# Feed-forward results: from one VectorE instruction per tile to a ScalarE scaling per tile and a GpSimd add per batch

## What was changed

ScalarE gets `scale_down`: it scales each tile's down projection out of PSUM into `result`, behind the tile's SiLUs (and, in a batch's third step, behind the second copy of x), ahead of the normalisation. GpSimd gets `add_residual`, once a batch over all three tiles, between its quantisations of the second and third product. VectorE's `finish` goes. TensorE's next down projection waits for ScalarE's scaling; VectorE waits for it before it writes `down_scale` anew; the store waits for GpSimd's add.

```diff
@@ sync
-                    wait_alone(sp, result_ready, b * TILES + TILES, passed)
+                    wait_alone(sp, result_ready, b + 1, passed)
@@ tensor
             def down(b, t):
                 pe.wait_ge(copied, b * TILES + (t + 1))
                 if t > 0 or later(b):
-                    pe.wait_ge(result_ready, b * TILES + t)
+                    pe.wait_ge(result_scaled, b * TILES + t)
@@ scalar
+            def scale_down(b, t, parity):
+                act.wait_ge(down_ready, b * TILES + (t + 1))
+                if t == 0 and (not isinstance(b, int) or b > 1):
+                    act.wait_ge(saved[parity], (b - parity) * 8)
+                nc.scalar.activation(result[parity][:, t, :], down_ps[0:P, 0:E], ACT.Copy, scale=down_scale[:, t:t + 1])\
+                    .then_inc(result_scaled, 1)
...
                     if t == TILES - 1 and live(it, TURN):
                         copy_x(1, it + TURN, 1 - parity)
+                    if live(fb, 0):
+                        scale_down(fb, ft, parity if t == TILES - 1 else 1 - parity)
                     if live(it, NORM):
                         norm(t, it + NORM)
@@ vector
                 dve.wait_ge(product_amax_ready, b * TILES + (t + 1))
+                if later(b):
+                    dve.wait_ge(result_scaled, b * TILES + (t - 2))
                 nc.vector.reciprocal(product_small[:, 0, col], product_amax[:, col]).then_inc(product_step, 1)
...
-            def finish(b, t, parity):
-                dve.wait_ge(down_ready, b * TILES + (t + 1))
-                if t == 0 and (not isinstance(b, int) or b > 1):
-                    dve.wait_ge(saved[parity], (b - parity) * 8)
-                nc.vector.scalar_tensor_tensor(out=result[parity][:, t, :], in0=down_ps[0:P, 0:E], scalar=down_scale[:, t:t + 1],
-                                               in1=resid_tile(b, t), op0=ALU.mult, op1=ALU.add).then_inc(result_ready, 1)
...
-                    if live(fb, 0):
-                        finish(fb, ft, parity if t == TILES - 1 else 1 - parity)
@@ gpsimd
+            def add_residual(b, parity):
+                wait_alone(pool, result_scaled, b * TILES + TILES, passed)
+                tt(result[parity][:, :, :], result[parity][:, :, :], resid[:, bass.ds(b * TILES, TILES), :], ALU.add)\
+                    .then_inc(result_ready, 1)
...
                 for t in range(TILES):
                     if live(it, GATE):
                         quantise_product(it, t)
+                    if t == 1 and live(it, FINISH):
+                        add_residual(it + FINISH, 1 - parity)
```

More of the change, by code:

```diff
@@ L1069, in feed_forward_stage @@
         down_ready = sem("f_down_ready")
+        result_scaled = sem("f_result_scaled")
         result_ready = sem("f_result_ready")
```

## The computation

```python
def _bitlinear(x, w):
    return jnp.einsum('bsi,oi->bso', _act_quant(x), _weight_quant(w))
gate = jax.nn.silu(_bitlinear(x, w_gate))      # 256 -> 1024
up = _bitlinear(x, w_up)
return _bitlinear(gate * up, w_down)           # 1024 -> 256
...
h = h + _L0_ffn_ref(_layernorm(h, axis=-1), L0_ffn_w_gate, L0_ffn_w_up, L0_ffn_w_down)
```

## Baseline

| before | |
|---|---|
| time, median of 3 | 1864.7 us (1861.3 to 1868.81) |
| the profiled execution: time, span | 1869.32 us, 1867.2 us |
| busy in the whole span | PE 86%, DVE 83%, ACT 72%, POOL 51% |
| busy in 1600 to 1700 us (feed-forward stage) | PE 88.79, DVE 93.48, ACT 73.08, POOL 43.64 us |
| granted TensorE clock in that stretch | 1.00 of full speed |
| POOL add of two operands, 128x375 bf16 (L928) | 973 ns mean |

### Profiler output for the unedited kernel

How to read it: one execution, slowest core, us unless ns; L and a number is a source line. 1 busy time by engine, 2 the same in 40 slices (tenths; PEclk the granted TensorE clock), 3 DMA queues, 4 the chain that set the end, 5 groups by cost and what they waited for, 6 DMA issues and landing times. The chain is left out here.

```text
span 1867.2 us, 38191 instructions
## 1 busy us (share of the span) xinstructions
PE 1606.2 (86%) x10466; PEld 933.9 (50%) x10466; DVE 1550.9 (83%) x3910; ACT 1345.9 (72%) x2701; POOL 961.0 (51%) x1550
## 2 busy tenths in 40 slices
PE   0489999999999999998999989999884888888887
PEld 0244445544444554444555445544432666666665
DVE  5378888888888888888888888888834999999997
ACT  2248877877877777887778787778674676767675
POOL 1335656656655655665665665565422444444443
PEclk9979999999999999999999999999996999999999
DMA  3223333333333333333233333333200010101011
GB/s 141 79 81 94 97 100 80 96 94 87 88 102 90 93 97 81 92 92 103 80 92 98 92 91 101 83 93 95 77 3 34 26 30 27 31 26 31 27 32 34
DMA packets 115013, 139.57 MB, mean 75 GB/s; under 512 B 8581, under 2 KB 101349, under 8 KB 114466
## 3 DMA queue, kind: packets, MB, share of 16 engines
q1 hardware_dynamic: 114978, 139.15, 26.8%
HBM read 68.81 MB, written 70.31 MB: 75 GB/s over the span
## 5 line engine op out<-in xcount | busy, mean ns | idle before, releaser
L717 DVE TENSOR_REDUCE maxima<-maxima_ps 125x1 f32<-125x375 f32 x1536 | 790.5, 541 | 119.7 <-PE maxima_ps L528 113.7
L594 ACT ACTIVATE probs<-scores_ps 125x750 f32<-125x750 f32 x768 | 589.8, 792 | 96.1 <-PE scores_ps L545 93.5
L528 PE MATMUL maxima_ps<-k_stack,q_stack 96*125 96x375 bf16 x1536 | 542.0, 359 | 99.3 <-DVE maxima L717 74.8
L528 PEld LDWEIGHTS maxima_ps<-k_stack,q_stack 96*125 96x125 bf16 x1536 | 208.4, 136 | 481.9 <-DVE maxima L717 357.0
L545 PE MATMUL scores_ps<-q_stack,k_stack 99*125 99x375 bf16 x1536 | 377.8, 328 | 3.0 <-ACT probs L594 1.8
L561 PE MATMUL heads_ps<-probs,values 125*32 125x375 f32 x3072 | 324.7, 495 | 0.0
L545 PEld LDWEIGHTS scores_ps<-q_stack,k_stack 99*125 99x125 bf16 x1536 | 207.4, 138 | 34.0 <-ACT probs L594 7.2
L1321 POOL TENSOR_SCALAR f_product_ints<-f_product,f_product_small 125x1024 f32<-125x1024 f32 x96 | 108.2, 1127 | 213.4 <-DVE f_product_small L1259 209.3
L1123 PE MATMUL gate_up_ps<-f_gu,f_x_ints_t 128*125 128x512 bf16 x768 | 184.1, 382 | 1.0 <-ACT f_x_ints_t L1198 0.6
L1244 DVE SCALAR_TENSOR_TENSOR f_product<-gate_up_ps,f_gate_up_scale,f_silu 125x512 f32<-125x512 f32 x192 | 135.6, 745 | 19.0 <-ACT f_silu L1186 16.6
L1193 ACT ACTIVATE f_product_t<-turned_ps 128x1000 bf16<-128x1000 f32 x96 | 96.0, 1000 | 54.6 <-PE turned_ps L1134 54.6
(11 more groups left out here) (133 smaller groups left out, 2696.4 us busy)
## 6 DMA issues: line engine op xcount, KB each, us to landing
q_stack<-q_scratch SPq DMA_DIRECT2D x64, 562.5 KB, 4.7
q_scratch<-parts SPq DMA_DIRECT2D x64, 281.2 KB, 3.2
k_stack<-k_scratch SPq DMA_DIRECT2D x64, 281.2 KB, 5.2
q_scratch<-parts SPq DMA_DIRECT2D x64, 187.5 KB, 3.8
out<-f_result SPq DMA_DIRECT2D x32, 375.0 KB
k_scratch<-parts SPq DMA_DIRECT2D x32, 281.2 KB, 3.3
x_sb<-x SPq DMA_DIRECT2D x32, 187.5 KB, 4.8
k_scratch<-parts SPq DMA_DIRECT2D x32, 187.5 KB, 3.9
```

The source lines that it names most:

```text
L528: nc.tensor.matmul(maxima_ps[0:P, u % 2, 0:T], q_stack[parity][0:ROWS, head, tile_cols(t)], k_stack[parity][0:ROWS, head // 2, :], start=T ...
L594: nc.scalar.activation(probs[:, n % TILES, 2 * k:2 * k + 2, :], scores_ps[0:P, k, :, 0:T], ACT.Exp, scale=float(D) ** -0.5).then_inc(probs ...
L717: nc.vector.tensor_reduce(maxima[:, t, head:head + 1], maxima_ps[0:P, u % 2, 0:T], axis=AX.X, op=ALU.max)\
```

## A guess before measuring

The prediction took a ring of waits through ScalarE, VectorE and GpSimd, not a single engine, to bound the kernel. Scaling in the ring +14, given back by VectorE -6, tail +2 made +10 us: 1875 us, range 1852 to 1888.

## On the chip

Run time stayed within half a per cent, up by 0.46%.

| | before | after |
|---|---|---|
| time, median of 10 | 1868.03 us | 1875.89 us |
| ratio | | 1.0046 (1.0036 to 1.0057) |
| span of the profiled execution | 1867.2 us | 1876.6 us |
| period of the feed-forward stage | 13.06 and 13.57 us in turn, mean 13.30 | 13.56 and 13.64 in turn, mean 13.62 |
| first to last centring of x in that stage | 404.8 us | 414.0 us |

The kernel became 7.9 us slower. The period is the time from the start of ScalarE's first centring of x (`f_x_centred`) for one batch to the same for the next, averaged over the last 29 of the 31 intervals; the two numbers are those of neighbouring batches. The stage grew by 9.2 us between the first centring and the last; the stretch behind the last centring grew from 40.7 to 43.1 us.

The account below looks back on a forecast made before the run.

Parts of the forecast that it names:

- ring of waits: Feed-forward stage: waits through ScalarE, VectorE and GpSimd set the period of about 13.3 us; no single engine bounds it.
- VectorE was not the bound: Third stage: VectorE, busy 93.48 of 100 us, does not bound; its 46.4 us of results are mostly outside the ring.
- The scaling in the ring: One ScalarE scaling per batch, between second copy of x and squares, adds 0.45 us or more; about +14 over 31 batches.
- The wait for the down projection: Before ScalarE's scaling: down projection ends at 1658.05, after the squares' old start of 1657.97; the scaling ends at about 1658.45.
- Given back by VectorE: VectorE reaches the factor of x ahead of GpSimd's big quantisation; GpSimd's 5.7 us wait for it goes, -6 us.
- The two other scalings and the add: ScalarE's other two scalings fall where it waits anyway; GpSimd's add, 2 us, fits its idle time except behind the last batch.
- The tail: Behind the last batch, GpSimd's add of 768 elements does not fit into idle time: +2 us.
- The most likely class: Whole kernel: slower by over 0.5%, chance 0.50; within 0.5% had 0.32, faster by over 0.5% had 0.18.

## Afterwards

### Why the prediction was right, and where its sizes were off

The forecast was 1875 us, 10 slower; measured were 1875.9, 7.9 slower than the 1868.0 of the kernel before in the same set of runs. That the time itself was hit within 1 us is partly luck: the forecast started from the first median, 1864.7, which lay 3.3 us lower. The steps are judged by the period, the time per batch in the feed-forward stage, read from one centring of x to the next.

**The main cause.** The kernel became slower because ScalarE's scaling of one tile in three was put into a ring of waits that sets the period: copy of the quantised x, squares, copy of the turned product, SiLU, product and largest magnitude on VectorE, quantisation of the product and of x on GpSimd, centring of x, and again the copy. With the scaling between the copy of x and the squares, the squares start 0.92 to 0.93 us behind the copy instead of 0.36. Moving only this scaling to a place behind the next batch's first SiLUs, with the same work on all engines, took the period from 13.62 to 13.07 us and the time from 1875.9 to 1864.3 us. Doubling it added 0.34 us to the mean period, 0.38 without the first and last interval: all of the 0.37 us that one scaling takes from start to start. Doubling the other two scalings of a batch added none.

**VectorE was not the bound, though it was busy 93.48 of 100 us.** This was the prediction's main step, and it held. The change took VectorE down to 77.07, and the time went up. A kernel in which VectorE kept the scaling and only the add went to GpSimd was busy there for 93.55 of 100 us, and at 1864.0 us it was 11.9 us faster than the change. The freed time became waiting: the idle time before VectorE's products went from 19.0 to 66.1 us, 64.9 of it for the SiLU. The Trainium skill, "Perfetto Trace Analysis", section "Optimizing Scalar/DVE Operations", says that with a saturated VectorE moving work to ScalarE, or even GpSimd, may make sense; here VectorE looked saturated by its share and was not what the period waited for, and the measurement decides. Nor was it TensorE, busy 88.79 of 100 us before: with the same matmuls, and one scaling moved, the period was 13.07 us.

**The scaling in the ring, forecast +14 us.** Taken as 0.45 us a batch, it measured 0.52 to 0.55 by the period, some 16 us over 30 batches. The wait for the down projection was foreseen, and the scaling itself taken as 0.40 us where 0.37 were measured. What the sum left out is the 0.12 us from the end of the down projection (1661.08) to the start of the scaling (1661.20): the squares began 0.49 us behind that end, and 0.57 us later behind the copy than before the change.

**Given back by VectorE, forecast -6 us.** In the kernel before, the result stood in front of the factor of x, and in every second batch GpSimd's quantisation started first and held the factor for 1.01 us. The exchange of these two on VectorE in the kernel before, and nothing else, brought the mean period from 13.30 to 13.09 us and the time to 0.9966 (0.9954 to 0.9979) of the kernel before, 6.3 us less. The forecast term was right, and the change contains it: there the factor took 163 ns in the mean and was never held.

**The two other scalings and the add, forecast as free.** They are. With those two still on ScalarE and only the first tile's moved, the period was 13.07 us, as short as with all three on VectorE and the factor in time (13.09); doubling the two left the period of the change at 13.60 us. Leaving out the add, with the residual missing from the output, left it at 13.64, and the kernel at 1.0044 (1.0027 to 1.0062) of the kernel before. GpSimd's add took 1.81 us where 2 were estimated.

**The tail, forecast +2 us.** The last down projection started 7.7 us before the end of the profiled execution before the change (1859.53 of 1867.2) and 9.7 after it (1866.89 of 1876.6): 2.0 us more, in which ScalarE's scaling is followed by the add of three tiles, 1.80 us.

**The sum.** By periods and tail it is about +16 - 6 + 2 = +12 us, and the profiled stage agrees: 9.2 us more from the first centring to the last and 2.4 behind it. The timed runs say +7.9, by the interval 6.7 to 10.6. The stages ahead, which the change leaves alone, began the feed-forward stage anywhere between 1415.4 and 1425.1 us in the profiles, so a few us between the two sums can't be assigned; the two profiled executions are 9.1 us apart, and there the stage began 2.3 us earlier after the change, which leaves 9.3 of the 11.6. The most likely class was said to be slower by over 0.5%, at even odds; the ratio of 1.0046 lies just inside the 0.5%, and its interval has the bound in it.

**What was not foreseen.** With VectorE scaling without the residual, and the add on GpSimd, I expected the long batches of the kernel before, with a period of 13.32 us. They were gone, at 13.11: VectorE's factor started 0.01 to 0.07 us ahead of GpSimd's quantisation in 28 of the 32 batches and was held in none, where in the held batches of the kernel before it started 0.11 to 0.12 us behind. So about a tenth of a us decides, and it is worth 0.5 us of that batch's period. Why the order came out so in this kernel was not shown.

### What to carry to other kernels

A busy share of 93% does not make an engine the bound: follow the waits round one period until they close, and ask of each moved instruction whether its new place is in that ring or takes the place of a wait. The same 0.37 us step cost its full length at one place of ScalarE's in-order stream and nothing at two others. Before moving work to another engine, try the order on the one that has it: putting the short instruction that others wait for ahead of the long one gained 6 us here, where moving all 46 us of results off that engine lost 8.

### What the runs showed of the hardware

A small VectorE instruction with both inputs in SBUF was held until GpSimd's quantisation of the product ended if it started 0.11 us or more behind it, and was not held if it started up to 0.07 us behind it. Two batches in the timeline of the kernel before:

```profile
1651.25 1.15 POOL L1321 TENSOR_SCALAR f_product_ints<-f_product,f_product_small 125x1024 f32<-125x1024 f32 x1 [0.84 <-DVE f_product_small L1259]
1651.25 0.15 DVE L1283 SCALAR_TENSOR_TENSOR f_x_small<-f_x_small 125x3 f32<-125x3 f32 x1
1651.32 0.15 DVE L1285 TENSOR_TENSOR f_x_small<-f_x_small,f_x_amax 125x3 f32<-125x3 f32 x1
...
1651.51 0.90 DVE L1289 SCALAR_TENSOR_TENSOR f_gate_up_scale<-f_x_small,w_step 125x6 f32<-125x6 f32 x1
...
1664.46 1.12 POOL L1321 TENSOR_SCALAR f_product_ints<-f_product,f_product_small 125x1024 f32<-125x1024 f32 x1 [1.07 <-DVE f_product_small L1259]
1664.57 1.01 DVE L1283 SCALAR_TENSOR_TENSOR f_x_small<-f_x_small 125x3 f32<-125x3 f32 x1
```

In the first batch the factor and the multiplication after it (L1285, 0.07 us behind GpSimd's start) take 0.15 us each, and the scales (L1289, 0.26 us behind it) end at 1652.41, with GpSimd's quantisation at 1652.40; in the second the factor (L1283) ends at 1665.58, with the quantisation. The products, which have one input in PSUM, take 745 ns on average before and 747 after the change, which added 1.81 us of GpSimd's work a batch. The Trainium skill, "SBUF — State Buffer", section "SBUF: two separate sides", tells of a port pair that VectorE and GpSimd share as an exclusive lock, taken by a VectorE instruction with two SBUF inputs against a GpSimd instruction that reads SBUF; these rows agree with it, but for the 0.07 us by which L1285 started later and was not held. What they add is that the order of start can swing from batch to batch by a tenth of a us: with it came periods of 13.06 and 13.57 us in turn, and with the factor put ahead of the result the long ones were gone.
